# Start of a four-layer graph kernel: first group normalised tile by tile, weight high parts moved to ScalarE, 14 warming products instead of 20

### Which function is being tuned?

```python
def _layernorm(x, axis=-1, eps=1e-05):
    m = jnp.mean(x, axis=axis, keepdims=True)
    v = jnp.var(x, axis=axis, keepdims=True)
    return (x - m) / jnp.sqrt(v + eps)
...
# L0, layer l of 2; x is (128, 64, 384), h = hidden state
m_left = jnp.einsum('bsh,oh->bso', h, W_left[l])
m_right = jnp.einsum('bsh,oh->bso', h, W_right[l])
u_left = jnp.einsum('bih,bjh->bij', h, m_left) / temper
u_right = jnp.einsum('bih,bjh->bij', h, m_right) / temper
u = u_left * adj_tri + u_left * diag_mask + u_right * jnp.swapaxes(adj_tri, 1, 2)
delta_exp_u = jnp.exp(u) * adj
attention = delta_exp_u / (jnp.sum(delta_exp_u, axis=2, keepdims=True) + 1e-10)
h_lin = jnp.einsum('bsh,oh->bso', h, W_lin[l]) + b_lin[l]
ctx = jnp.matmul(attention, h_lin)
h = jax.nn.relu(_layer_norm(ctx, ln_a[l], ln_b[l]))
...
h = jnp.maximum(_layernorm(x, axis=-1), 0.0)
x = x + _L0_gnn_ref(h, adj, ...)
h = jnp.maximum(_layernorm(x, axis=-1), 0.0)
x = x + _L1_gnn_ref(h, adj, ...)
h = jnp.maximum(_layernorm(x, axis=-1), 0.0)
x = x + _L2_gnn_ref(h, adj, ...)
h = jnp.maximum(_layernorm(x, axis=-1), 0.0)
x = x + _L3_gnn_ref(h, adj, ...)
```

### Which lines change?

Three things at the start of the program; nothing after the first group's projections is touched.

1. Group 0's norm runs tile by tile: statistics, variance, power, shift, `z_sb` and the turns are issued for tile 0 and then tile 1, each with its own semaphore step. GpSimd's power is two instructions of one column instead of one of two.
2. The high parts of matrices 1 and 2 (six chunks of 128x384) are copied by ScalarE instead of VectorE: matrix 1 ahead of `n_keep(Group(0), 0, 1)`, matrix 2 behind it and ahead of `normed(Group(1), 0, 1)`. The low parts and matrix 0 stay on VectorE.
3. TensorE runs 14 products of zeros instead of 20.

```diff
@@ GpSimd
-            norm_root(Group(0))
+            pool.wait_ge(first_variance, 1)
+            nc.gpsimd.tensor_tensor(rstd[:, 0:1], ve[:, 0:1], halfs[:, 1, 0:1], ALU.pow).then_inc(first_root, 1)
+            pool.wait_ge(*step("row_variance", Group(0), 0))
+            nc.gpsimd.tensor_tensor(rstd[:, 1:2], ve[:, 1:2], halfs[:, 1, 1:2], ALU.pow).then_inc(sems["row_rsqrt"], 1)
@@ TensorE
-            keep_clock(20)
+            keep_clock(14)
             pe.wait_ge(eye_in, 16)
-            turn_all(Group(-1))
+            for t in range(T):
+                pe.wait_ge(*step("row_normed", Group(0), t))
+                for c in range(C):
+                    by_half = h_bank[:, c].rearrange("p (a b k) -> p b a k", a=2, b=2)
+                    mm = nc.tensor.transpose(by_half[:, t], z_sb[:, t, c * P:(c + 1) * P], ident)
+                    if t == T - 1:
+                        mm.then_inc(sems["h_turned"], 1)
             n_rest(Group(0), 0)
@@ ScalarE
+            def first_high(m, c):
+
+                act.wait_ge(w_part_in[m][c], 16)
+                if m == 1 and c == 0:
+                    act.wait_ge(first_hi, C)
+                nc.scalar.activation(w_hi[:, m, c], w_raw[:, m, c], ACT.Identity).then_inc(first_hi, 1)
...
-            normed(Group(0), 0, 1)
+            for t in range(T):
+                act.wait_ge(*((first_shift, 1) if t == 0 else step("row_shift", Group(0), 0)))
+                nc.scalar.activation(z_sb[:, t], x_of(Group(0), t), ACT.Identity, bias=negb[:, t:t + 1],
+                                     scale=rstd[:, t:t + 1]).then_inc(sems["row_normed"], 1)
             for c in range(C):
                 act.wait_ge(*step("h_turned", Group(0), c))
                 nc.scalar.activation(h_hi[:, 0, c, 0:GT], h_bank[:, c], ACT.Relu).then_inc(sems["h_high"], 1)
             for c in range(C):
                 act.wait_ge(*step("h_low", Group(0), c))
                 nc.scalar.activation(h_full[:, 0, c], h_bank[:, c], ACT.Relu).then_inc(sems["h_relu"], 1)
+            for c in range(C):
+                first_high(1, c)
             n_keep(Group(0), 0, 1)
+            for c in range(C):
+                first_high(2, c)
             normed(Group(1), 0, 1)
@@ VectorE
-            stats_of(Group(0))
-            shift_of(Group(0))
-            first_high(0, 0)
+            for t in range(T):
+                dve.wait_ge(x_first if t == 0 else x_loaded[0], 16)
+                nc.vector.bn_stats(stats[:, t], x_of(Group(0), t)).then_inc(sems["row_stats"], 1)
+                dve.wait_ge(*step("row_stats", Group(0), t))
+                nc.vector.bn_aggr(mv[:, t], stats[:, t]).then_inc(sems["row_moments"], 1)
+                dve.wait_ge(*step("row_moments", Group(0), t))
+                nc.vector.tensor_scalar(ve[:, t:t + 1], mv[:, t, 1:2], LN_EPS, None, ALU.add).then_inc(
+                    first_variance if t == 0 else sems["row_variance"], 1)
+            for t in range(T):
+                dve.wait_ge(*((first_root, 1) if t == 0 else step("row_rsqrt", Group(0), 0)))
+                nc.vector.scalar_tensor_tensor(out=negb[:, t:t + 1], in0=mv[:, t, 0:1], scalar=-1.0,
+                                               in1=rstd[:, t:t + 1], op0=ALU.mult, op1=ALU.mult).then_inc(
+                                                   first_shift if t == 0 else sems["row_shift"], 1)
+                if t == 0:
+                    first_high(0, 0)
             first_low(0, 0)
             first_high(0, 1)
             first_low(0, 1)
@@
             first_low(0, 2)
             stats_of(Group(1))
-            first_high(1, 0)
             first_low(1, 0)
             shift_of(Group(1))
             for m, c in ((1, 1), (1, 2), (2, 0), (2, 1), (2, 2)):
-                first_high(m, c)
                 first_low(m, c)
```

More of the change, by code:

```diff
@@ L257, in graph_layers @@
         first_hi, first_lo = sem("first_hi"), sem("first_lo")
+        first_variance, first_root, first_shift = (sem(n) for n in "first_variance first_root first_shift".split())
         halfs_set, ones_set, v_set, lin_set, warm = (sem(n) for n in "halfs_set ones_set v_set lin_set warm".split())
```

### Where does the old version spend its time?

One profiled execution on the slowest core, in us unless ns is written; L12 is line 12 of the kernel. 1 busy time (PEld: TensorE's weight loads), 2 busy tenths in 40 slices (PEclk: granted clock), 3 DMA queues, 4 the chain that ended last, 5 costly groups with the idle time before them and its releaser, 6 DMA issues.

```text
span 370.9 us, 9507 instructions; the slowest of 8 cores (370.2 to 370.9 us)
## 1 busy us (share of the span) xinstructions
PE 359.0 (97%) x3738; PEld 322.0 (87%) x3738; DVE 271.3 (73%) x693; ACT 177.9 (48%) x420; POOL 128.4 (35%) x154
## 2 busy tenths in 40 slices
PE   8999999999999999999999999999989998899996
PEld 8889898998988899998888888988968987889985
DVE  4964643527776879787887877767999898969493
ACT  3545736544764282664634336326533626261452
POOL 3121221045553534143620200105255465353740
PEclk9999999999999999999999999999999999999999
DMA  7998402200110200202100220200200000101002
GB/s 190 251 187 255 164 1 65 65 1 3 64 39 26 68 3 2 65 2 65 36 32 2 65 65 0 65 2 1 65 0 3 3 0 3 44 2 45 2 2 87
DMA packets 9404, 18.90 MB, mean 51 GB/s; under 512 B 1936, under 2 KB 6544, under 8 KB 9360
## 3 DMA queue, kind: packets, MB, share of 16 engines
q1 hardware_dynamic: 9072, 18.04, 17.4%
q10 hardware_dynamic: 288, 0.26, 0.2%
HBM read 16.72 MB, written 1.57 MB: 49 GB/s over the span
## 4 chain that ended last, share of the span: by engine, by line
PE 41%; DVE 10%; issue 7%; POOL 4%; ACT 4%; POOLq 0%; DVEq 0%; ACTq 0%
PE psum L667 17%; PE psum L664 8%; PE psum L736 2%; PE psum L774 2%; DVE s_sb L1452 2%; PE psum L721 2%; PE psum L829 2%; DVE v_x L1421 2%; PE psum L748 1%; PE psum L627 1%; POOL y L486 1%; PE psum L812 1%; PE psum L757 1%; POOL y L484 1%; DVE y L1548 1%
## 5 line engine op out<-in xcount | busy, mean ns | idle before, releaser
L667 PE MATMUL psum<-w_hi,h_hi 128*128 128x384 f32 x240 | 85.8, 359 | 2.2 <-DVE turned_or_lin L1540 1.4
L664 PE MATMUL psum<-h_hi,w_hi 128*128 128x256 f32 x288 | 83.9, 292 | 2.0 <-DVE x_all L1529 0.7
L664 PE MATMUL psum<-h_lo,w_hi 128*128 128x256 f32 x288 | 80.8, 283 | 0.0
L664 PE MATMUL psum<-h_hi,w_lo 128*128 128x256 f32 x288 | 80.7, 282 | 0.0
L667 PE MATMUL psum<-w_lo,h_hi 128*128 128x384 f32 x240 | 80.4, 336 | 0.0
L667 PE MATMUL psum<-w_hi,h_lo 128*128 128x384 f32 x240 | 80.1, 335 | 0.0
L664 PEld LDWEIGHTS psum<-h_hi,w_hi 128*128 128x128 f32 x288 | 54.8, 190 | 9.9 <-issue 6.3
L664 PEld LDWEIGHTS psum<-h_lo,w_hi 128*128 128x128 f32 x288 | 54.7, 191 | 0.1
L664 PEld LDWEIGHTS psum<-h_hi,w_lo 128*128 128x128 f32 x288 | 54.7, 191 | 0.1
L667 PEld LDWEIGHTS psum<-w_hi,h_hi 128*128 128x128 f32 x240 | 44.9, 188 | 10.4 <-issue 4.5
L667 PEld LDWEIGHTS psum<-w_hi,h_lo 128*128 128x128 f32 x240 | 45.1, 188 | 0.1
(11 more groups left out here) (141 smaller groups left out, 701.8 us busy)
## 6 DMA issues: line engine op xcount, KB each, us to landing
w_raw<-w_all SPq DMA_DIRECT2D x16, 576.0 KB, 4.1
rows_all<-v_all SPq DMA_DIRECT2D x15, 192.0 KB, 7.2
w_raw<-w_all SPq DMA_DIRECT2D x9, 192.0 KB, 7.7
out<-x_all SPq DMA_DIRECT2D x8, 192.0 KB, 2.0
x_all<-x_in SPq DMA_DIRECT2D x3, 384.0 KB, 9.9
adjq<-adjs SPq DMA_DIRECT2D x1, 256.0 KB, 6.0
adjt<-adjs SPq DMA_DIRECT2D x1, 256.0 KB, 7.9
adj_n<-adjs SPq DMA_DIRECT2D x1, 256.0 KB, 6.4
```

The costliest lines, as they stand in the source:

```text
L664: mm = nc.tensor.matmul(dst, w[:, s_, c, o * P:(o + 1) * P], h[:, c, 0:GT], start=(k == 0), stop=(k == 3 * C - 1))
L667: mm = nc.tensor.matmul(dst, h[:, c, row:row + P], w[:, s_, c], start=(k == 0), stop=(k == 3 * C - 1) and F.i < LAST)
```

### What were the times without the change?

| what | value |
|---|---|
| median of 3 runs | 373.64 us |
| profiled execution, its own time | 372.73 us |
| its span, slowest core (cores 370.2 to 370.9) | 370.9 us |
| PE busy | 359.0 us (97%) |
| DVE busy | 271.3 us (73%) |
| ACT busy | 177.9 us (48%) |
| POOL busy | 128.4 us (35%) |
| granted TensorE clock, all cores | 1.000 |

### What was expected?

TensorE was taken to set the time, busy for 359.0 of 370.9 us. Gains of 1.0 us in all, the first projection's 0.3 included, gave 373.64 - 1.0 = 372.6 us, range 371.9 to 373.4 us.

### Faster or slower?

The kernel needs nearly the same time, 0.21% less.

| | before | after |
|---|---|---|
| median of 16 executions | 373.51 us | 372.60 us |
| ratio after to before, undisturbed executions | | 0.9979, 95% interval 0.9970 to 0.9988 |
| profiled execution, its own time | 372.73 us | 373.14 us |
| its slowest core | 370.9 us | 371.3 us |
| its other cores | 370.2 to 370.9 us | 369.8 to 370.5 us |

What follows compares the result with a forecast made beforehand.

Steps and rivals of the forecast that it cites:

- high parts that VectorE no longer makes ahead of projection 3: Matrix 1: three high parts (0.35 us each) off VectorE let j = 4 start at about 14.35 instead of 15.32; 0.7 us.
- The early start: First projection: could begin at about 9.0 instead of 9.34 us, held by matrix 0's third chunk and VectorE; worth 0.3 us.
- its first step: Start of TensorE: with six fewer products and tile 0's norm earlier, group 0's turns could end about 1.3 us sooner.
- a microsecond at the start is a microsecond at the end: Whole kernel: what TensorE saves in the first 20 us reaches the end nearly whole.
- The margin of group 1's norm: ScalarE, after six added copies: norm ends at 15.8 us (14.54 before), while TensorE wants it at about 16.4.
- The 2 us loss: Group 1: norm margin missed, so turning and emptying banks hold TensorE 2 us, giving 374.6 us; no separate chance given.

### Why was the prediction right in its sum, and what it left out?

The prediction was 372.6 us, 1.0 us less than before, by two gains: 0.3 us from an earlier first projection and 0.7 us from high parts that VectorE no longer makes ahead of projection 3. The measured median was 372.60 us, the ratio 0.9979 (0.9970 to 0.9988), which is 0.8 us less.

**The main cause of the gain is that VectorE no longer makes the high parts of the second matrix.** It used to alternate a 0.35 us copy and a 0.56 us subtraction while TensorE waited for the third copy. With the copies on ScalarE and nothing else changed, the kernel took 372.38 us against 373.04 (ratio 0.9987, interval 0.9978 to 0.9996), and the time from projection 3 to projection 4 fell from 2.12 to 1.41 us. The prediction had 0.7 us for this, and that is what was measured. In the first profiled execution of the full change this term came out at 0.5 us: the stretch was 1.50 to 2.03 us on six of the seven cores with a full clock and 1.18 on the seventh, mean 1.61. On core 0 there ScalarE waited 0.49 and 1.12 us for chunks of weights, and TensorE then for ScalarE. When the changed kernel was measured again, the stretch was 1.42 to 1.49 us on all eight cores, so the shortfall belongs to that execution and the late arrival of its chunks, and not to the change.

**The early start is worth 0.26 us, as forecast, though its first step was off.** The prediction let the turns of group 0 end 1.3 us sooner. They began 1.3 us sooner but ended only 0.8 us sooner (at 8.14 us instead of 8.93 on the mean of the seven cores that kept their clock). The prediction read this step from core 3, where the products ran until the turns; on five of the eight cores TensorE already waited 0.05 to 1.07 us for the norm before the change. Of the 0.8 us, projection 1 kept 0.26: it began at 10.82 us on the mean of the eight cores before and at 10.56 us after, without the core that lost its clock (0.23 us on the same seven cores). The chunks of the first matrix and VectorE's queue still gate it, as the prediction argued: on core 0 VectorE waited 0.26 us for the third chunk and ended its low part at 10.69 us, and projection 1 began at 10.97. The tile-wise norm by itself gave 0.13 us on the mean core and no difference that the time can show (ratio 0.9999, 0.9990 to 1.0008).

**That a microsecond at the start is a microsecond at the end held to 0.2 us.** Span less the start of the first score matmul is 351.0 to 351.2 us on all sixteen cores of the two traces.

**The margin of group 1's norm held on most cores.** The prediction put its end at 15.8 us and TensorE's need at 16.4. In the first profiled execution it ended at 16.69 on core 0 (15.39 + 1.30), and the turns began at 16.87 without a wait. On core 6, where the third chunk of the third matrix came late, TensorE waited 0.39 us, on core 7 0.17 us. The cores with a full clock had gained 0.77 us at the start of projection 4 (14.32 us, against 15.09 for all eight before) and 0.61 us at the first score, so 0.16 us was lost between, about half of it in these two waits. When measured again the norm ended at 15.3 to 16.2 us and no core waited. The 2 us loss that the prediction named as its strongest rival didn't come.

**The step that was missing is the clock.** The prediction took the six products left out as time given back and asked nothing of what the idle TensorE does to its clock. With 14 products TensorE stood idle for up to 1.67 us and then worked sparsely. On the core with the longest of these waits the granted clock fell to half, 1.2 GHz, from before 11 us to 14 us, and its span was 371.3 us while its neighbours took 369.8 to 370.5. Over two measurements of the changed kernel 12 of 208 core executions show this, and with 20 products put back none of 80. An execution ends with its slowest core, so one such core costs all of it 1.0 to 1.3 us: the median is 373.16 and 373.22 us with one, 372.15 and 371.95 without. With 14 products as the only change the kernel got slower, 373.39 us against 373.04 (ratio 1.0016, 1.0007 to 1.0025), with 25 of 88 core executions low; with 8 in the changed kernel it took 373.54 against 373.10 (ratio 1.0014, 1.0005 to 1.0023), with at least 44 of 80.

So the removal has two sides that nearly cancel. On cores that keep the clock it is worth 0.03 to 0.25 us (mean span 369.93 and 369.71 us in the two measurements, against 369.96 with 20 products), and in 9 of 26 executions it cost over 1 us. The ratios with 14 and with 20 products, 0.9979 and 0.9982, can't be told apart.

That the median met the forecast to 0.01 us is partly luck. The forecast was taken off 373.64 us, while the median before turned out as 373.51. And the 15 undisturbed executions form two groups, nine from 371.91 to 372.67 and six from 373.03 to 373.42, so that the median stands at the upper edge of the lower one; with two more low executions it would have been near 373.

The Trainium skill's page "TensorE: Matmul & The Clock Gate", section "Part 1: The HAM clock gate (the "warmup" mystery)", states that the hardware watches activity in free-running periods that don't reset when a kernel starts, so that the moment of a change varies between runs. The traces agree: the same 28 product records, begun at 0.99 us on every core, ended anywhere from 5.74 to 6.75 us, and of cores with like idle times only some lost their clock. With 14 products as the only change, core 0 waited 1.81 us ahead of its turns and kept its clock, while core 3 waited 0.63 us and lost it. What exactly must coincide isn't settled here; the idle time just ahead of the turns alone doesn't decide it. Nor was a number between 14 and 20 tried.

### What carries over to other kernels?

Warming products that look like a delay can also be what holds the clock until real work is dense; before taking some out, find the latest moment at which any core's data arrives, and look at the spread of times and at every core's clock, not at the median alone. In a program on all cores, a loss that struck one core in seventeen struck 9 of 26 executions. Where two engines could share a chain of alternating steps, the gain is the wait at the consumer (0.7 us here for 1.05 us of copies taken out of the chain), and the chain's next limit, in one execution here the arrival of the chunks, can be read from the waits of the engine that took the work.

### What did the runs show of the hardware that I had not expected?

- A core can lose its clock in a start that is only in part idle, after the clock has just risen. In the changed kernel core 3 had ended its products by 5.74 us at the full rate (median 275 ns each, against 421 ns on a core that stayed at the low one), stood idle for 1.67 us, turned sparsely until 9.03 us, and then read 0.84 in the stretch from 10 to 11 us and 0.50 up to 14 us. The price is 1.4 to 1.6 us of that core's span (371.29 against 369.93 us in one comparison, 371.28 against 369.71 in the other).
- The record of the granted clock didn't show a low clock that lasted from the start. With 8 products two cores read 1.00 in every stretch up to 16 us; on one of them the matmuls start 0.21 us apart until 12.8 us, and 0.12 us apart afterwards. The spacing of equal matmuls is the surer reading. The Trainium skill's page "TensorE: Matmul & The Clock Gate", section "Seeing it yourself", warns that trace events of the clock have been observed to be unreliable; this trace agrees with that.
- GpSimd's power of one column took 0.56 us and of two columns 0.71 us, so splitting it by tile saves the first tile only 0.15 us of the power itself and adds 0.4 us of GpSimd time. With the statistics split as well, core 0 had the first tile's root 1.70 us after its statistics began instead of 2.45, and the second tile's after 2.51.
